# Another order of the last iteration's calls on TensorE, VectorE and ScalarE in a group norm, channel attention projection and batch norm kernel on eight cores

## The edit

The last iteration's calls on TensorE, VectorE and ScalarE are put in another order. The chunk statistics of item a stand earlier on TensorE and VectorE, `project_qk(a, 7)` and `turn_qk(a)` stand earlier, and `project_v(b, 4)` to `project_v(b, 7)` move from before the end of item b's queries and keys to between the later rounds of item a and of item b. Three `keep_warm` calls (8 plain matmuls on data nobody reads) are left out. Where the new order needs them, waits are added; the second and third late reload now also wait for the last item's values. GpSimd's order is the same.

```diff
@@ -308,6 +308,7 @@
             sp.wait_ge(pooled_done, (B - 1) * TILES + LAST_PAIRED[-1] + 1)
             reload(LATE[0])
             sp.wait_ge(qk_done, B * LC)
+            sp.wait_ge(v_done, B)
             reload(LATE[1])
             reload(LATE[2])
             sp.wait_ge(squared, B * TILES)
@@ -559,28 +560,28 @@
             square(b, 1)
             exps(c, 3)
             square(b, 2)
+            square_qk(a)
             square(b, 3)
-            square_qk(a)
             root_norms(a)
             square(b, 4)
+            copy_qk(a)
             copy_gram(c)
             square(b, 5)
-            copy_qk(a)
             square(b, 6)
+            load_exp()
+            exps(a, 0)
             square(b, 7)
-            exps(a, 0)
             exps(a, 1)
             exps(a, 2)
             square_qk(b)
             root_norms(b)
-            load_exp()
+            exps(a, 3)
             copy_qk(b)
-            exps(a, 3)
             exps(b, 0)
             exps(b, 1)
             exps(b, 2)
+            exps(b, 3)
             copy_gram(a)
-            exps(b, 3)
             copy_attention(a)
             copy_attention(b)
             copy_gram(b)
@@ -616,6 +617,7 @@
                     wait(dve, qkv_done, (b - 1) * COUNTED + t + 1)
                 else:
                     wait(dve, qk_done, b * LC)
+                    wait(dve, v_done, b)
                 dst = pooled[:, t, :].rearrange("p (a b) -> p a b", a=LOW)
                 dve.wait_ge(x_landed[s], loads(n))
                 dve.tensor_copy(first[:, t:t + 1], slots[:, s, 0:1])
@@ -778,61 +780,61 @@
                 chunk_sums(b, 1)
             b, a, c = B - 1, B - 2, B - 3
             round_max(c, 1)
+            copy_e(c, 0)
+            chunk_dev(a, 1)
+            chunk_var(a, 1)
             pool_tile(b, 0)
-            copy_e(c, 0)
             round_max(c, 2)
-            chunk_dev(a, 1)
             copy_e(c, 1)
-            chunk_var(a, 1)
+            pool_tile(b, 1)
             round_max(c, 3)
+            pool_tile(b, 2)
             copy_e(c, 2)
-            pool_tile(b, 1)
-            pool_tile(b, 2)
+            pool_tile(b, 3)
+            chunk_sums(b, 0)
             copy_e(c, 3)
-            pool_tile(b, 3)
+            norms_qk(a)
             output_copy(c)
-            chunk_sums(b, 0)
-            norms_qk(a)
+            copy_v(a)
+            chunk_dev(b, 0)
+            scale_qk(a)
             normalise(c)
+            chunk_var(b, 0)
             centre(c)
-            chunk_dev(b, 0)
-            copy_v(a)
-            chunk_var(b, 0)
-            scale_qk(a)
             pool_tile(b, 4)
             pool_tile(b, 5)
+            chunk_sums(b, 1)
             add_cov(c)
-            chunk_sums(b, 1)
+            pool_tile(b, 6)
             chunk_dev(b, 1)
+            round_max(a, 0)
             chunk_var(b, 1)
-            round_max(a, 0)
-            pool_tile(b, 6)
             pool_tile(b, 7)
             chunk_sums(b, 2)
+            round_max(a, 1)
             copy_e(a, 0)
             chunk_dev(b, 2)
-            round_max(a, 1)
             chunk_var(b, 2)
             copy_e(a, 1)
             round_max(a, 2)
             norms_qk(b)
+            round_max(a, 3)
             copy_e(a, 2)
             scale_qk(b)
-            round_max(a, 3)
+            copy_e(a, 3)
             round_max(b, 0)
-            copy_e(a, 3)
+            output_copy(a)
+            normalise(a)
             round_max(b, 1)
-            output_copy(a)
+            centre(a)
+            copy_e(b, 0)
             copy_v(b)
-            normalise(a)
-            copy_e(b, 0)
-            centre(a)
             round_max(b, 2)
             copy_e(b, 1)
             round_max(b, 3)
             copy_e(b, 2)
+            copy_e(b, 3)
             add_cov(a)
-            copy_e(b, 3)
             output_copy(b)
             double_mixed()
             normalise(b)
@@ -894,8 +896,14 @@
             def group_means(b, i):
                 cols = slice(*chunks(b)[i])
                 pe.wait_ge(mean_ready, chunk_no(b, i) + 1)
+                if i == 0:
+                    wait(pe, o_copied, b - 1)
                 pe.matmul(group_sums[:, cols], lhsT=group, rhs=mean_c[:, cols], start=True, stop=True,
                           skip_group_check=True).then_inc(group_mean, 1)
+
+            def group_mean_read(b, i):
+
+                pe.wait_ge(dev_ready, chunk_no(b, i) + 1)
 
             def group_vars(b, i):
                 cols = slice(*chunks(b)[i])
@@ -941,6 +949,9 @@
 
             def turn_qk(a):
 
+                wait(pe, normed, min(a, B - 2))
+                if a == B - 1:
+                    pe.wait_ge(e_copied, a * ROUNDS - 1)
                 for lc in range(LC):
                     pe.wait_ge(qk_scaled, a * LC + lc + 1)
                     for s in range(2):
@@ -978,6 +989,8 @@
                 wait(pe, e_copied, n)
                 if k == 0:
                     wait(pe, normed, a)
+                if (a, k) == (B - 2, ROUNDS - 1):
+                    pe.wait_ge(qk_copied, B)
                 for u in range(2):
                     for lc in range(LC):
                         for mc in range(LC):
@@ -989,6 +1002,8 @@
             def mix(a, k):
 
                 pe.wait_ge(e_copied, a * ROUNDS + k + 1)
+                if k == 0:
+                    pe.wait_ge(v_copied, a + 1)
                 for u in range(2):
                     hd = 2 * k + u
                     cc, r = divmod(hd * DH, P)
@@ -1122,89 +1137,86 @@
                 project_v(b, 1)
                 project_v(b, 2)
             b, a, c = B - 1, B - 2, B - 3
+            project_qk(a, 3)
+            turn_e(c, 0)
             scores(c, 1)
-            turn_e(c, 0)
-            project_qk(a, 3)
+            group_means(a, 1)
+            turn_e(c, 1)
+            group_vars(a, 1)
+            group_sums_read(a, 1)
+            mix(c, 0)
+            scores(c, 2)
             project_v(a, 3)
-            scores(c, 2)
-            turn_e(c, 1)
-            mix(c, 0)
-            group_means(a, 1)
-            group_vars(a, 1)
+            project_v(a, 4)
+            project_qk(a, 4)
+            turn_e(c, 2)
             scores(c, 3)
-            turn_e(c, 2)
-            group_sums_read(a, 1)
+            project_v(a, 5)
+            project_qk(a, 5)
+            project_v(a, 6)
             mix(c, 1)
-            project_qk(a, 4)
-            project_v(a, 4)
-            project_qk(a, 5)
-            project_v(a, 5)
+            project_qk(a, 6)
+            project_qk(a, 7)
             mix(c, 2)
             turn_e(c, 3)
-            project_qk(a, 6)
-            project_v(a, 6)
             mix(c, 3)
             project_v(a, 7)
-            project_qk(a, 7)
+            group_means(b, 0)
             turn_output(c)
-            group_means(b, 0)
             group_vars(b, 0)
+            turn_qk(a)
             gram_product(c)
             project_v(b, 0)
             project_qk(b, 0)
+            project_v(b, 1)
             covariance(c)
-            turn_qk(a)
             project_qk(b, 1)
-            project_v(b, 1)
             group_means(b, 1)
             scores(a, 0)
+            project_qk(b, 2)
             group_vars(b, 1)
-            project_qk(b, 2)
+            project_qk(b, 3)
             project_v(b, 2)
-            project_qk(b, 3)
+            scores(a, 1)
+            project_qk(b, 4)
+            turn_e(a, 0)
             project_v(b, 3)
-            project_qk(b, 4)
-            project_v(b, 4)
-            turn_e(a, 0)
             group_means(b, 2)
-            scores(a, 1)
             project_qk(b, 5)
-            project_v(b, 5)
             group_vars(b, 2)
+            turn_e(a, 1)
             group_sums_read(b, 2)
             mix(a, 0)
-            turn_e(a, 1)
             scores(a, 2)
             project_qk(b, 6)
-            project_v(b, 6)
+            project_qk(b, 7)
+            scores(a, 3)
+            turn_e(a, 2)
             mix(a, 1)
-            project_v(b, 7)
-            project_qk(b, 7)
-            turn_e(a, 2)
-            scores(a, 3)
+            project_v(b, 4)
+            project_v(b, 5)
             mix(a, 2)
             turn_qk(b)
-            keep_warm(3, 0)
+            project_v(b, 6)
+            turn_e(a, 3)
             scores(b, 0)
-            turn_e(a, 3)
+            mix(a, 3)
             scores(b, 1)
-            mix(a, 3)
-            keep_warm(3, 6)
             turn_output(a)
-            keep_warm(2, 6)
             turn_e(b, 0)
+            project_v(b, 7)
             scores(b, 2)
+            turn_e(b, 1)
             mix(b, 0)
-            turn_e(b, 1)
+            scores(b, 3)
+            turn_e(b, 2)
+            mix(b, 1)
             gram_product(a)
-            scores(b, 3)
-            mix(b, 1)
-            turn_e(b, 2)
+            turn_e(b, 3)
+            mix(b, 2)
             covariance(a)
-            mix(b, 2)
-            turn_e(b, 3)
```

(2 more changed lines are left out.)

## The computation

```python
# x: (16, 1024, 64, 64) f32, 8 heads of 32 channels, low resolution 16 x 16 = 256 positions
def block(x, w_qkv, temperature, w_proj, bn_gamma, bn_beta):
    xr = group_norm(x, 32).reshape(b, c, 16, 4, 16, 4).mean(axis=(3, 5))
    qkv = einsum('bchw,oc->bohw', xr, w_qkv)
    q, k, v = to_heads(split(qkv, 3))                    # (b, 8, 256, 32) each
    q, k = l2norm(q), l2norm(k)
    attn = softmax(einsum('bhld,bhmd->bhlm', q, k) * temperature)
    o = einsum('bhlm,bhmd->bhld', attn, v)
    o = resize(o, (64, 64), 'bilinear')
    o = einsum('bchw,oc->bohw', o, w_proj)
    o = (o - mean(o, (0, 2, 3))) * rsqrt(var(o, (0, 2, 3)) + 1e-5) * bn_gamma + bn_beta
    return x + o
```

## The kernel as it stood

| | us |
|---|---|
| median of 3 runs | 1025.96 (1025.71 to 1033.01) |
| the profiled execution's own time | 1027.29 |
| span of its slowest core (core 1) | 1025.5 |
| spans of the 8 cores | 1017.7 to 1025.5 |
| mean granted TensorE clock, cores 0 to 3 / 4 to 7 | 0.865 to 0.868 / 0.891 to 0.9 |

### One profiled run, no edit

The page is one execution under the profiler, slowest core; times in us unless marked ns, Lnnn a source line. Parts: engine busy times, 40 slices in busy tenths (PEclk is TensorE's granted clock), DMA queues, the critical chain, the costliest instruction groups (busy, mean ns, idle before and its releaser), DMA issues.

```text
span 1025.5 us, 11531 instructions; the slowest of 8 cores (1017.7 to 1025.5 us)
## 1 busy us (share of the span) xinstructions
PE 852.9 (83%) x3798; PEld 514.3 (50%) x3798; DVE 751.3 (73%) x839; ACT 776.2 (76%) x998; POOL 656.9 (64%) x651
## 2 busy tenths in 40 slices
PE   0055889999999999999899989898898899999970
PEld 0023456555555555555555555555555556655530
DVE  2255777887979888888878888788786756577770
ACT  3465786988979898989888979797977644477770
POOL 5477776777777968787868777777776610344320
PEclk9986788888888888888888888888886889999995
DMA  9999999999999999999999999999999526499999
GB/s 289 344 337 340 342 337 341 342 338 342 344 344 344 343 343 344 342 341 342 342 341 348 342 342 346 339 343 342 341 340 343 170 93 220 180 294 317 351 350 328
DMA packets 25596, 329.49 MB, mean 321 GB/s; under 512 B 2624, under 2 KB 3648, under 8 KB 6080
## 3 DMA queue, kind: packets, MB, share of 16 engines
q1 hardware_dynamic: 25536, 328.75, 93.8%
HBM read 295.19 MB, written 33.55 MB: 321 GB/s over the span
## 4 chain that ended last, share of the span: by engine, by line
DMA 32%; PE 25%; DVE 19%; POOL 9%; issue 8%; SPq 2%; POOLq 1%; ACT 1%; DVEq 0%
DMA slots<-item 32%; DVE slots L628 10%; POOL slots L367 8%; PE ps L1261 8%; DVE slots L690 3%; PE ps L996 3%; PE ps L969 3%; PE ps L917 3%; PE ps L984 2%; DVE neg_max L682 2%; PE ps L1223 2%; SPq L287 2%; PE ps L933 1%; PE ps L1233 1%; POOL slots L409 1%
## 5 line engine op out<-in xcount | busy, mean ns | idle before, releaser
L482 ACT ACTIVATE slots<-slots 128x4096 uint8<-128x4096 f32 x128 | 475.4, 3723 | 55.2 <-DMA slots<-item 55.1
L367 POOL TENSOR_TENSOR slots<-slots 128x2048 f32<-128x2048 f32 x95 | 430.1, 4534 | 79.3 <-DMA slots<-item 68.4
L628 DVE TENSOR_REDUCE slots<-slots 128x256 f32<-128x2048 f32 (+1 forms) x128 | 361.5, 2827 | 39.6 <-POOL slots L367 39.4
L917 PE MATMUL ps<-slots 128*128 128x512 f32 x512 | 265.7, 655 | 3.1 <-POOL slots L409 3.1
L933 PE MATMUL ps<-slots 128*128 128x256 f32 x512 | 151.7, 435 | 10.2 <-POOL slots L409 10.2
L510 ACT ACTIVATE slots<-ps,neg_max 128x256 f32<-128x256 f32 x256 | 118.1, 482 | 44.3 <-DVE neg_max L682 28.3
L917 PEld LDWEIGHTS ps<-slots 128*128 128x128 f32 x512 | 98.7, 208 | 94.6 <-issue 93.7
L933 PEld LDWEIGHTS ps<-slots 128*128 128x128 f32 x512 | 104.7, 214 | 61.2 <-issue 33.2
L682 DVE TENSOR_REDUCE neg_max<-ps 128x4 f32<-128x1024 f32 x64 | 78.0, 1219 | 47.0 <-PE ps L969 46.8
L996 PE MATMUL ps<-slots 128*32 128x256 f32 x512 | 77.9, 429 | 22.5 <-DVE slots L690 18.8
L886 DVE TENSOR_TENSOR slots<-slots,ps 128x1024 f32<-128x1024 f32 x64 | 77.9, 1219 | 21.7 <-ACT ps L604 19.0
(11 more groups left out here) (100 smaller groups left out, 926.4 us busy)
## 6 DMA issues: line engine op xcount, KB each, us to landing
slots<-item SPq DMA_DIRECT2D x138, 2048.0 KB, 25.2
out<-slots SPq DMA_DIRECT2D x14, 2048.0 KB, 28.0
out<-slots SPq DMA_DIRECT2D x8, 512.0 KB, 15.2
slots<-w_qkv_t SPq DMA_DIRECT2D x1, 3072.0 KB, 32.4
wp_t<-w_proj_t SPq DMA_DIRECT2D x1, 1024.0 KB, 18.8
wp_n<-w_proj SPq DMA_DIRECT2D x1, 1024.0 KB, 21.6
con<-tables SPq DMA_DIRECT2D x1, 524.0 KB, 4.2
```

Of the source, the lines that this page charges most:

```text
L367: pool.tensor_tensor(paired_rows[m % 2].rearrange("p (a r w) -> p a r w", r=2, w=W), rows[:, :, 0:2, :], rows[:, :, 2:4, :], ALU.add)\
L482: act.activation(junk[:, n % 2, :], slots[:, s, :], ACT.Square, bias=slots[:, s, 0:1], scale=-1.0, accum_out=sumsq[:, b % 2, t:t + 1]).the ...
L628: dve.tensor_reduce(dst, src, AX.XY, ALU.add).then_inc(pooled_done, 1)
L917: last = pe.matmul(bank(lc), lhsT=pooled[:, t, lc * P:(lc + 1) * P], rhs=w_t[:, t, 0:2 * TD], start=(t == 0), stop=(t == TILES - 1), skip_ ...
```

## Timing with the edit

The kernel needs nearly the same time, 0.36% less.

The kernel after took 1023.51 us (median of 14 runs, 1019.87 to 1029.87) beside 1027.8 us of the kernel before in the same comparison (14 runs): ratio 0.9964, 95% interval 0.9948 to 0.998, so 3.7 us faster, with 2.1 to 5.3 us inside the interval. The forecast was 9 us. In some executions the cores of one die show a lower granted clock and take longer (one of the kernel before took 1036.23 us at 0.82 on one die and 0.88 on the other); the ratios and the mean spans of the 8 cores leave them out.

The account below looks back on a forecast made before the run. DMA bounds the kernel while items stream in and in the place stage; in between, a chain of engine hand-overs and TensorE does. Terms 3.5 + 5 + 0.5 sum to 9 us, so 1017.0 us, range 1008 to 1027.

Parts of the forecast that it names:

- 3.5 us for the earlier statistics of item 14: GpSimd's 6.55 us wait for VectorE's deviation goes; item 14's second half some 8 us earlier, 3.5 left at item 15's first projection.
- two other counterforces: Squares and variance the last item's first chunk still needs, now behind other calls; reasons only 3.5 of 8 us arrive.
- squares behind item 14's queries: The last item's first chunk needs its squares, now behind those of item 14's queries; part of why 8 us becomes 3.5.
- variance behind the scaling: VectorE's variance for the last item's first chunk now stands behind the scaling; part of why 8 us becomes 3.5.
- 5 us less work in a full TensorE: Four value projections of 1.0 us each and one mix leave TensorE ahead of the last query and key product: 5 us.
- Third step: Last rounds: about 1 us gained from tighter transposes, as much lost where the last queries' copy stands behind an exponential.
- One for one to the end: Whatever the stretch between loading and place stage loses, the place stage starts earlier by, and the end comes earlier equally.

Follow-up runs that it names:

- second comparison: The kernel after, with no edit, run once more beside the kernel before: 1018.25 us beside 1023.86, ratio 0.9943 (0.9928 to 0.9958).

## Looking back

### Why the prediction was right in its direction and wrong in its size

Predicted was 1017.0 us, 9 us under the kernel before, in a range of 1008 to 1027. Measured was 1023.51 us beside 1027.8, ratio 0.9964 (0.9948 to 0.998), 3.7 us faster; in a second comparison 0.9943 (0.9928 to 0.9958).

**The main cause of the gain** is the new order of statistics and attention rounds, and not the moved value projections. With the four value projections of item 15 put back in front, the new order alone still ran at a ratio of 0.995 (0.9922 to 0.9977). With the values moved alone, in the old order, the ratio was 1.0009 (0.9968 to 1.0051). The traces of one chip give the same ranking at the first batch norm product, measured from item 14's first group variance: the order brings it 4.3 us forward (128.9 to 124.6 us), the moved values 2.2 us in the old order (128.9 to 126.7), and in the new one they shorten the stretch they leave by 2.8 us. Of the order's 4.3 us, 1.9 lie between item 15's group mean and group variance (3.6 to 1.7 us), where VectorE has item 14's norms done sooner and forms the deviation ahead of item 13's normalisation, and 1.0 is a `mix` that left the full TensorE. No run took the order apart further.

**Step that failed most: 3.5 us for the earlier statistics of item 14.** The prediction expected item 14's second half to be projected 8 us earlier, and 3.5 us of that to be left at the first projection of item 15. None was: that projection began 0.9 us later (57.2 to 58.2 us after item 14's group variance, means of 8 cores), and item 15's group variance, some 4 us ahead of it, only 1.2 us earlier (53.7 to 52.5 us; 2.1 us on a chip with a higher clock). Item 14's last query projection did end 4.6 us earlier (49.8 to 45.2 us). But the new order puts it ahead of item 13's last two `mix` calls. The last of them started 3.5 us later, and item 15's group mean, which stands behind it, 0.7 us later (50.1 to 50.8 us). The prediction had named two other counterforces. The squares behind item 14's queries cost nothing: GpSimd waited 3.68 us for them and was still done ahead of the group mean. The variance behind the scaling kept GpSimd waiting 1.85 us instead of 0.76. And the turn of item 14's queries, which had stood behind item 15's first projection, now stood ahead of it and waited 1.32 us for item 13's normalisation. The next bound is near, too. With 3.4 us of TensorE's work on item 14 left out, the stretch up to item 15's group variance shrank by only 1.3 us, to 49.6 us, and at 342 GB/s eight tiles of 2.1 MB take an estimated 49 us to arrive. By that estimate 4.7 us was about all this stretch had to give.

**Step with the right sum for partly wrong reasons: 5 us less work in a full TensorE.** From item 15's group variance to the end of its queries the time fell from 37.9 to 32.6 us, 5.3 us. But the four value projections were worth 2.7 to 2.8 us of it and not 4. In part they are shorter than the 1.0 us assumed for each (4 instructions took 1.03 us from start to end, and a new group started every 0.87 us at the full clock). In the old order, moreover, TensorE waited once it was relieved (idle time 0.5 us, then 1.3). In the new order the 1.3 us of idle time are there with the values in front as well: they are the wait for item 13's normalisation. The rest is the `mix` that left (1.0 us) and, in part, a higher granted clock of that stretch (0.90 before and 0.93 after, means of 8 cores), which the prediction did not name. That 5.3 came so near to 5 is luck: terms that were missing made up for one that was too large.

**Third step: nothing net in the last rounds.** The prediction expected 1 us gained and as much lost, yet put 0.5 us into its sum; the rounds took 29.7 us before and 29.3 after, and the way to the first product 0.4 us more. That held but for the 0.5. The values do fit where the dummy matmuls had been: the rounds took 29.3 us with them or with five dummies. The eight dummies had taken 4.05 us there (1.46, 1.56 and 1.03), and not 1.46 us for six as the prediction read it, for each is two instructions of the profile. In the old order the values did not fit free of charge, for there the rounds grew from 29.7 to 30.7 us.

**One for one to the end.** This step held as well. With dummy matmuls that kept the first product back by 7.3 us (8.6 us in the two executions traced), the time rose by 9.1 us, with some 2 us of uncertainty, and the mean span of the 8 cores by 7.6 us. Late reloads started about 15 us later in the kernel before changed nothing that could be seen (143.2 against 143.5 us from product to end).

**What stays open.** The traces of after have the first product 6.4 and 6.6 us earlier than the one trace of before, the end times gain 3.7 us in one comparison (2.1 to 5.3) and 5.8 us in the other (4.3 to 7.4). Part of the first difference is the execution that was traced, 2.2 us under its own median. In the second comparison most of the lead is in the end time, where the kernel before was not traced. No run shows a mechanism that takes back the rest in the first, and two were looked for, the later reloads and a place stage that hides its start.

### What to carry to other kernels

Moving a dependent step earlier gains only up to the next in-order wait on each engine it passes through. Before pricing such a move, follow the one value through every engine's queue (here sum, square, mean, deviation, variance) and ask what stands in front of it now, what the new order has put behind the step that moved up, and how near the pace of the loads is. A long wait in a timeline costs something only if the engine's next result would have been needed sooner: here 3.68 us cost nothing, while the move of a short call ahead of another on VectorE brought 1.9 us. Work taken from a full engine can be worth less than its duration: 3.5 us of projections brought 2.7 to 2.8.

### What the runs showed of the hardware

In the old order (the kernel before with late reloads) TensorE was idle for 3.3 of the 8 us ahead of item 15's group variance, and ran right behind it at the lower level of its clock, 1.2 GHz (granted clock 0.50), for 6 us; later in the same stretch it was granted 1.00, 2.4 GHz. Core 0:

```profile
803.30:806.30 3.00, 2.97 (x8) 2.52 (x9) 2.19 (x7) 2.01 (x2) 1.70 (x4) 0.50 0.95 320
806.30:809.30 3.00, 3.00 (x8) 2.37 (x8) 3.00 (x3) 1.72 (x2) 3.00 (x5) 0.50 0.79 261
809.30:812.00 2.70, 2.70 (x9) 1.46 (x9) 2.70 (x1) 2.56 (x2) 2.70 (x1) 0.93 0.24 85
812.00:822.00 10.00, 10.00 (x47) 6.48 (x46) 6.34 (x10) 8.51 (x7) 4.44 (x14) 1.00 0.01 2
```

In the new order with the value projections put back in front, three shorter gaps (1.32 and 0.83 us ahead of the variance, 1.31 us behind it) stand in its place, and the 8 us behind the variance show a mean granted clock of 0.79 on core 2:

```profile
800.00:808.00 8.00, 6.63 (x26) 5.38 (x27) 7.91 (x9) 5.54 (x6) 5.75 (x9) 0.79 0.91 308
```

Over the 8 cores the granted clock of these 8 us was 0.62 in the old order and 0.82 in the new one on that chip, there with single cores between 0.57 and 1.00. Since TensorE also waited 1.3 us of the 8 for item 13's normalisation in the new order, the net is small, by an estimate from these numbers: 8.0 x 0.62 = 5.0 us of work at full clock against 6.7 x 0.82 = 5.5. The page "TensorE: Matmul & The Clock Gate" of the Trainium skill says, under "What's actually happening", that "the default state is throttled, and activity releases the throttle"; by that rule the low clock behind a gap is what one should find, and the rows agree.
